# A recommender kernel: one of 32 row gathers of every second tile is fetched by SyncE, row by row

## The chip, the core and the metric

One core of a Trainium2 chip. The metric is the time of one execution on the device, in microseconds, median of several runs. The core's engines work each on an instruction stream of its own: TensorE (PE; its weight loads are PEld), VectorE (DVE), ScalarE (ACT), GpSimd (POOL) and SyncE (SP). They meet at semaphores. SyncE and GpSimd issue DMA transfers, which 16 DMA engines carry out.

## The reference

For 2048 samples with 32 sparse fields each, a row of 64 float32 numbers is looked up in each field's table of 6250 rows. From the 32 rows of a sample come a linear term, the inner products of all pairs of rows, and the outer product of their sum; all three are contracted with weights to 256 numbers, and a small network with two tanh layers gives one number a sample.

```python
emb = tables[jnp.arange(F)[None, :], sparse]
Lz = jnp.einsum('bfe,dfe->bd', emb, Wz) + bz
inner = jnp.einsum('bie,bje->bij', emb, emb)
Lp_inner = jnp.einsum('bij,dij->bd', inner, Wpi) + bpi
s = emb.sum(axis=1)
outer = s[:, :, None] * s[:, None, :]
Lp_outer = jnp.einsum('bij,dij->bd', outer, Wpo) + bpo
L1 = Lz + Lp_inner + Lp_outer + B1
h = jnp.tanh(jnp.concatenate([L1, dense], axis=1) @ W1 + b1)
h = jnp.tanh(h @ W2 + b2)
out = (h @ W3 + b3)[:, 0]
```

A sparse number outside 0 to 6249 is brought into its field's table: a negative one counts from the end, a larger one is cut to the last row.

## The kernel before

The batch is cut into 16 tiles (NT) of 128 samples. The rows of a tile are 128 x 32 = 4096 rows of 256 B, fetched by 32 calls (CALLS) of an indirect DMA on GpSimd (L184). A call fetches 128 rows, one for each partition: partition p holds field p % 32 of the call's sample p // 32. The row numbers for all calls are computed at the start by VectorE (L334 to L339) into `rows_all`; the sums and their semaphores are `first_rows_ready` and `all_rows_ready`.

The 32 calls of a tile fall in four quarters (NQ) of eight (CQ). `emb` has two halves for even and odd tiles. Each quarter has a semaphore `gathered[parity][j]`; the quarter of tile t may overwrite its place once TensorE has transposed that quarter of tile t - 2 (`transposed`, L181). So GpSimd can be nearly two tiles ahead.

For each quarter TensorE makes four transposes into `ps_t` (L193 to L201), VectorE copies them to `embT` (L361) and sums over the fields (L363), TensorE makes 16 Gram products (L211), ScalarE writes `linT` (L452), and VectorE and ScalarE move the Gram blocks (L327). Between the transposes TensorE works off the contractions of the tile before (L228, L237, L246) and its network (L255 to L271), in an order written out by hand in `step` (L276).

When the fourth quarter of a tile is summed, VectorE writes `s_now` and raises `s_ready` (L375). SyncE waits for it (L159), stores the sums twice to DRAM (L161), waits for these stores (L162), and loads them back rotated into `s_rot`, about 1 MB in two transfers (L167). VectorE needs `s_rot` for the pairs product (L381) behind the first quarter of the next tile. SyncE's stream is: the 15 loads of the start (L141 to L155), then this loop over the 16 tiles, then the store of the result (L169). After the last tile the contractions, the network and the store run alone.

Of the kernel before, what the change touches and what calls it, by code (L numbers as in the profile page):

```python
# [5 lines left out]
ALU = mybir.AluOpType  # L6
ACT = mybir.ActivationFunctionType
F32 = mybir.dt.float32
I32 = mybir.dt.int32
AX_X = mybir.AxisListType.X  # L10

P = 128
NQ = 4
DMA_INC = 16


def build_rec(nc, sparse_t, dense_t, tables, wz_t, wpi_t, wpo_a, wpo_b, w1, w2, w3,
              bias_cols, b3, ident, stack2, field_base, out):
    F, V, E = tables.shape
    B = out.shape[0]  # L20
    D1 = w1.shape[1]
# [3 lines left out]
    NT = B // TB  # L25
    SPC = P // F
    CALLS = TB // SPC
    CQ = CALLS // NQ
# [2 lines left out]
    FH = F // 2  # L31
    JW = F // 4
    NR = E // 4 + 1
    DH = D1 // P
    assert E == 64 and F == 32 and DH == 2 and L2 == P and NT % 2 == 0
    rows = tables.rearrange("f v e -> (f v) e")

    with ExitStack() as ctx:  # L38
        def sb(name, shape, dt=F32):
            return ctx.enter_context(nc.sbuf_tensor(name, shape, dt))  # L40
# [4 lines left out]
        def sem(name):  # L45
            return ctx.enter_context(nc.semaphore(name))
# [5 lines left out]
        wpi_sb = sb("wpi_sb", [P, JW, D1])  # L52
        wpo_sb = sb("wpo_sb", [P, NR, D1])
        wpo_mirror = sb("wpo_mirror", [P, NR, D1])
        w1_sb = sb("w1_sb", [P, DH, D1])
        w1_dense = sb("w1_dense", [DD, D1])
        w2_sb = sb("w2_sb", [P, DH, L2])
        w3_sb = sb("w3_sb", [P, 1])
        bias_sb = sb("bias_sb", [P, bias_cols.shape[1]])
        b3_sb = sb("b3_sb", [1, 1])  # L60
        l1_bias = sb("l1_bias", [P, DH])
        l1_half = sb("l1_half", [P, 2, DH])
        dense_sb = sb("dense_sb", [DD, B])
# [5 lines left out]
        bounded = sb("bounded", [P, NT * CALLS])  # L69
        from_end = sb("from_end", [P, NT * CALLS])  # L70
        rows_all = sb("rows_all", [P, NT * CALLS], I32)

        emb = sb("emb", [P, 2, CALLS, E])
        embT = sb("embT", [P, NQ, PQ * P])
# [3 lines left out]
        s_now = sb("s_now", [E, TB])  # L78
        s_rot = sb("s_rot", [P, NR, TB])
        pairs = sb("pairs", [P, NR, TB])  # L80
        l1 = sb("l1", [P, DH, TB])
        h1 = sb("h1", [P, DH, TB])
# [11 lines left out]
        raw_loaded = sem("raw_loaded")  # L94
        raw_rest_loaded = sem("raw_rest_loaded")
        base_loaded = sem("base_loaded")
        id_loaded = sem("id_loaded")
        wz_loaded = sem("wz_loaded")
        wpi_loaded = sem("wpi_loaded")
# [9 lines left out]
        gathered = [[sem(f"gathered{b}{j}") for j in range(NQ)] for b in range(2)]  # L109
        transposed = sem("transposed")  # L110
# [21 lines left out]
        def quarter(t, j):  # L132

            return t * NQ + (j + 1)
# [3 lines left out]
        @block.sync  # L138
        def _(sp):

            sp.dma_start(raw[:, 0:CALLS], sparse_t[:, 0:CALLS]).then_inc(raw_loaded, DMA_INC)  # L141
            sp.dma_start(raw[:, CALLS:], sparse_t[:, CALLS:]).then_inc(raw_rest_loaded, DMA_INC)
            sp.dma_start(id_sb[:], ident).then_inc(id_loaded, DMA_INC)
            sp.dma_start(stack_sb[:], stack2).then_inc(id_loaded, DMA_INC)
            sp.dma_start(bias_sb[:], bias_cols).then_inc(bias_loaded, DMA_INC)
            sp.dma_start(wz_sb[:], wz_t).then_inc(wz_loaded, DMA_INC)
            sp.dma_start(wpi_sb[:], wpi_t).then_inc(wpi_loaded, DMA_INC)
            sp.dma_start(wpo_sb[:], wpo_a).then_inc(wpo_loaded, DMA_INC)
            sp.dma_start(wpo_mirror[:], wpo_b).then_inc(wpo_loaded, DMA_INC)
            sp.dma_start(w1_sb[:], w1[0:D1, :].rearrange("(c p) n -> p c n", p=P)).then_inc(mlp_loaded, DMA_INC)  # L150
            sp.dma_start(w1_dense[:], w1[D1:, :]).then_inc(mlp_loaded, DMA_INC)
            sp.dma_start(w2_sb[:], w2.rearrange("(c p) n -> p c n", p=P)).then_inc(mlp_loaded, DMA_INC)
            sp.dma_start(w3_sb[:], w3).then_inc(mlp_loaded, DMA_INC)
            sp.dma_start(dense_sb[:], dense_t).then_inc(mlp_loaded, DMA_INC)
            sp.dma_start(b3_sb[:], b3.rearrange("(a n) -> a n", a=1)).then_inc(mlp_loaded, DMA_INC)  # L155

            with sp.Fori(0, NT) as t:

                sp.wait_ge(s_ready, t + 1)  # L159
                for h in range(2):  # L160
                    sp.dma_start(s_dram[h * E:(h + 1) * E, :], s_now[:]).then_inc(s_stored, DMA_INC)  # L161
                sp.wait_ge(s_stored, (t + 1) * (2 * DMA_INC))  # L162
                for h in range(2):
                    chunks = NR - h
                    src = bass.AP(tensor=s_dram.tensor, offset=h * TB,
                                  ap=[[TB, E], [2 * TB, chunks], [1, TB]])
                    sp.dma_start(s_rot[h * E:(h + 1) * E, 0:chunks, :], src).then_inc(rot_loaded, DMA_INC)  # L167
            sp.wait_ge(y_ready, 1 + NT)
            sp.dma_start(out.rearrange("(a n) -> a n", a=1), y_sb[:]).then_inc(out_stored, DMA_INC)  # L169
            sp.wait_ge(out_stored, DMA_INC)  # L170

        @block.gpsimd
        def _(pool):
            for t in range(NT):
                for j in range(NQ):
                    if t == 0 and j == 0:
                        pool.wait_ge(first_rows_ready, 1)
                    if t == 1 and j == 0:
                        pool.wait_ge(all_rows_ready, 1)
                    if t >= 2:  # L180
                        pool.wait_ge(transposed, quarter(t - 2, j))  # L181
                    for c in range(j * CQ, (j + 1) * CQ):
                        n = t * CALLS + c
                        nc.gpsimd.indirect_dma_start(  # L184
                            out=emb[:, t % 2, c, :], out_offset=None, in_=rows,
                            in_offset=bass.IndirectOffsetOnAxis(ap=rows_all[:, n:n + 1], axis=0),
                        ).then_inc(gathered[t % 2][j], DMA_INC)

        @block.tensor
        def _(pe):  # L190
            def transposes(t, parity, use, j):

                pe.wait_ge(gathered[parity][j], use * (CQ * DMA_INC))  # L193
                if not (isinstance(t, int) and t == 0 and j == 0):

                    pe.wait_ge(embT_ready, quarter(t, j - 1))
                for k in range(PQ):
                    c = j * CQ + 2 * k
                    mm = nc.tensor.transpose(ps_t[:, k * P:(k + 1) * P],  # L199
                                             emb[:, parity, c:c + 2, :].rearrange("p c e -> p (c e)"), id_sb[:])  # L200
                mm.then_inc(transposed, 1)  # L201
# [38 lines left out]
            def contract_outer(t, lo, hi):  # L240
                if lo == 0:
                    pe.wait_ge(pairs_ready, t + 1)
                for i in range(lo, hi):
                    d, c = divmod(i, NR)
                    k = P if c < NR - 1 else E
# [65 lines left out]
            t, parity = NT - 1, 1  # L311
# [19 lines left out]
        def _(dve):  # L331
            def number_rows(lo, hi):

                nc.vector.tensor_scalar(bounded[:, lo:hi], raw[:, lo:hi], float(-V), float(V - 1),  # L334
                                        ALU.max, ALU.min).then_inc(rows_step, 1)
                nc.vector.tensor_scalar(from_end[:, lo:hi], raw[:, lo:hi], 0.0, float(V),
                                        ALU.is_lt, ALU.mult).then_inc(rows_step, 1)
                dve.wait_ge(rows_step, 2 if lo == 0 else 4)
                return nc.vector.scalar_tensor_tensor(  # L339
                    out=rows_all[:, lo:hi], in0=bounded[:, lo:hi], scalar=base_sb[:, 0:1], in1=from_end[:, lo:hi],  # L340
                    op0=ALU.add, op1=ALU.add)
# [3 lines left out]
            number_rows(0, CALLS).then_inc(first_rows_ready, 1)  # L345
            dve.wait_ge(raw_rest_loaded, DMA_INC)
            number_rows(CALLS, NT * CALLS).then_inc(all_rows_ready, 1)

            dve.wait_ge(bias_loaded, DMA_INC)
            nc.vector.tensor_tensor(l1_half[:, 0, :], bias_sb[:, 0:DH], bias_sb[:, DH:2 * DH],  # L350
# [213 lines left out]
```

## Time and profile before

| | |
|---|---|
| median of 3 runs | 681.14 us (678.55 to 681.37) |
| profiled execution | 680.72 us |
| its span, first to last instruction | 678.9 us |
| busy: TensorE / weight loads | 538.8 us (79%) / 490.0 us (72%) |
| busy: VectorE / ScalarE | 285.0 us (42%) / 326.9 us (48%) |
| busy: GpSimd | 483.9 us (71%), 512 indirect transfers |
| DMA moved | 43.88 MB |

The busy share is the time in which an instruction of the engine ran; the pauses between instructions are not in it, and a TensorE at work counts as busy whatever its granted clock. The chain of waits goes back from the last instruction to what released it, step by step. In the timeline a line is a start, a duration, the engine, the line of the kernel, the operation, what it writes and reads, and in brackets how long the engine had stood and what ended that. "SPq" lines are the instructions by which SyncE issues transfers; their duration is that of the issue, not of the transfer.

### The profile page before, as it was taken

How to read it: one execution, taken by the hardware profiler on the slowest of the kernel's cores; microseconds unless marked ns; L12 is line 12 of the kernel's file. 1: busy time of each engine (PE TensorE's matmuls, PEld its weight loads, DVE VectorE, ACT ScalarE, POOL GpSimd, SP SyncE). 2: the span in 40 equal slices, each digit the busy share in tenths (PEclk: the TensorE clock that was granted, in tenths of full speed). 3: DMA queues.
4: the chain of work that ended last, by engine and by line, in shares of the span. 5: the costliest groups of instructions: out<-in, count | busy, mean ns of one | idle time of the engine just before them, and what ended most of it. 6: DMA issues, size and time to landing. Idle time of an engine off the chain costs nothing.

```text
span 678.9 us, 11273 instructions
## 1 busy us (share of the span) xinstructions
PE 538.8 (79%) x4224; PEld 490.0 (72%) x4224; DVE 285.0 (42%) x754; ACT 326.9 (48%) x842; POOL 483.9 (71%) x516
## 2 busy tenths in 40 slices
PE   0328989797898888788697889888897887887897
PEld 0218878686887778678596878777796786777786
DVE  1355525354343535343354444335443443543430
ACT  0465636554454555444456355445634454553530
POOL 5777777777777777777777777777777777777600
PEclk9999969697887989888897888879889796978978
DMA  8614151321414123141412314141141414114130
GB/s 309 237 28 94 28 94 28 70 51 29 91 27 94 26 61 59 27 93 27 94 25 47 74 27 94 26 95 25 32 89 26 95 25 92 28 31 93 26 69 0
DMA packets 55396, 43.88 MB, mean 65 GB/s; under 512 B 9971, under 2 KB 46659, under 8 KB 54851
## 3 DMA queue, kind: packets, MB, share of 16 engines
q1 hardware_dynamic: 38852, 26.87, 17.1%
q0 software_dynamic: 16384, 16.81, 11.9%
q8 instruction: 8, 0.13, 0.1%
q14 instruction: 8, 0.07, 0.0%
q10 hardware_dynamic: 144, 0.00, 0.0%
HBM read 42.59 MB, written 1.06 MB: 64 GB/s over the span
## 4 chain that ended last, share of the span: by engine, by line
POOL 71%; issue 23%; PE 4%; DMA 1%; ACT 1%; DVE 0%; POOLq 0%; DVEq 0%
POOL emb L184 71%; PE ps_l L228 1%; PE ps_l L246 1%; PE ps_l L237 1%; ACT linT L452 0%; DMA emb<-tables,rows_all 0%; DMA raw<-sparse_t 0%; PE ps_mlp L258 0%; PE ps_mlp L265 0%; POOLq L38 0%; PE ps_mlp L271 0%; PE ps_mlp L255 0%; ACT h L467 0%; PE ps_s L220 0%; DVE embT L361 0%
## 5 line engine op out<-in xcount | busy, mean ns | idle before, releaser
L184 POOL DMA_INDIRECT emb<-tables,rows_all x512 | 483.7, 945 | 159.2 <-issue 155.7
L452 ACT COPY linT<-embT 64x256 f32<-64x256 f32 x256 | 162.7, 635 | 276.7 <-DVE embT L361 274.4
L361 DVE COPY embT<-ps_t 128x512 f32<-128x512 f32 x64 | 44.3, 692 | 272.5 <-PE ps_t L199 272.4
L327 ACT COPY gram<-ps_g 32x64 f32<-32x64 f32 x512 | 136.4, 266 | 39.9 <-PE ps_g L211 33.5
L327 DVE COPY gram<-ps_g 32x64 f32<-32x64 f32 x512 | 135.4, 264 | 38.1 <-PE ps_g L211 31.7
L246 PE MATMUL ps_l<-pairs,wpo_sb 128*128 128x128 f32 (+1 forms) x1088 | 147.7, 294 | 0.0
L228 PE MATMUL ps_l<-linT,wz_sb 128*128 128x128 f32 x1024 | 146.9, 312 | 0.1
L228 PEld LDWEIGHTS ps_l<-linT,wz_sb 128*128 128x128 f32 x1024 | 142.8, 227 | 3.3 <-issue 2.5
L246 PEld LDWEIGHTS ps_l<-pairs,wpo_sb 128*128 128x128 f32 (+1 forms) x1088 | 138.3, 205 | 7.6
L199 PE MATMUL ps_t<-id_sb,emb 128*128 128x128 f32 x256 | 49.3, 324 | 100.7 <-DMA emb<-tables,rows_all 100.6
L199 PEld LDWEIGHTS ps_t<-id_sb,emb 128*128 128x128 f32 x256 | 32.7, 161 | 109.5 <-DMA emb<-tables,rows_all 67.9
L211 PE MATMUL ps_g<-embT 64*128 64x128 f32 x1024 | 90.7, 319 | 17.5 <-DVE embT L361 17.3
L211 PEld LDWEIGHTS ps_g<-embT 64*128 64x128 f32 x1024 | 77.1, 218 | 26.4 <-DVE embT L361 23.5
L237 PE MATMUL ps_l<-gram,wpi_sb 128*128 128x128 f32 x512 | 63.8, 278 | 0.0
L237 PEld LDWEIGHTS ps_l<-gram,wpi_sb 128*128 128x128 f32 x512 | 59.6, 192 | 1.8
L363 DVE TENSOR_REDUCE s_half<-embT 128x16 f32<-128x512 f32 x64 | 43.9, 686 | 2.2
L381 DVE TENSOR_TENSOR pairs<-ps_s,s_rot 128x2048 f32<-128x2048 f32 x16 | 36.5, 2282 | 7.7 <-DMA s_rot<-s_scratch 7.7
L390 DVE TENSOR_SCALAR l<-ps_l,l_bias 128x128 f32<-128x128 f32 x32 | 9.7, 346 | 55.6 <-PE ps_l L246 55.6
L258 PE MATMUL ps_mlp<-l,w_sb 128*128 128x128 f32 x128 | 22.9, 302 | 0.0
L271 PE MATMUL ps_mlp<-h,w_sb 128*1 128x128 f32 x32 | 8.3, 356 | 17.7 <-ACT h L467 17.7
L462 ACT ACTIVATE h<-ps_mlp,bias_sb 128x128 f32<-128x128 f32 x32 | 10.0, 364 | 22.4 <-PE ps_mlp L258 22.0
L258 PEld LDWEIGHTS ps_mlp<-l,w_sb 128*128 128x128 f32 x128 | 16.7, 190 | 3.9
(27 smaller groups left out, 108.4 us busy)
## 6 DMA issues: line engine op xcount, KB each, us to landing
s_rot<-s_scratch SPq DMA_DIRECT2D x16, 544.0 KB
emb<-tables,rows_all POOLq DMA_INDIRECT x512, 2.4
s_rot<-s_scratch SPq DMA_DIRECT2D x16, 512.0 KB
wpo_sb<-wpo_a SPq DMA_DIRECT2D x1, 2176.0 KB, 16.3
wpo_mirror<-wpo_b SPq DMA_DIRECT2D x1, 2176.0 KB, 21.7
wz_sb<-wz_t SPq DMA_DIRECT2D x1, 2048.0 KB, 8.6
wpi_sb<-wpi_t SPq DMA_DIRECT2D x1, 1024.0 KB, 10.7
s_scratch<-s_now SPq DMA_DIRECT2D x32, 32.0 KB
```

Of the source, the lines that this page charges most:

```text
L184: nc.gpsimd.indirect_dma_start(out=emb[:, t % 2, c, :], out_offset=None, in_=rows, in_offset=bass.IndirectOffsetOnAxis(ap=rows_all[:, n:n ...
L199: mm = nc.tensor.transpose(ps_t[:, k * P:(k + 1) * P], emb[:, parity, c:c + 2, :].rearrange("p c e -> p (c e)"), id_sb[:])
L211: mm = nc.tensor.matmul(ps_g[:, j % 2, h * PQ + k, :], x, x, start=True, stop=True)
L228: nc.tensor.matmul(ps_l1[:, d, :], wz_sb[:, f, d * P:(d + 1) * P], linT[:, parity, f, :], start=(i == 0), stop=False)
L237: nc.tensor.matmul(ps_l1[:, d, :], wpi_sb[:, j, d * P:(d + 1) * P], gram[:, parity, j, :], start=False, stop=False)
L246: mm = nc.tensor.matmul(ps_l1[:, d, :], wpo_sb[0:k, c, d * P:(d + 1) * P], pairs[0:k, c, :], start=False, stop=(i == DH * NR - 1))
L258: mm = nc.tensor.matmul(ps_mlp[:, m, :], w1_sb[:, k, m * P:(m + 1) * P], l1[:, k, :], start=False, stop=(k == DH - 1))
L327: last = copy(dst, src)
L361: nc.vector.tensor_copy(embT[:, j, :], ps_t[:]).then_inc(embT_ready, 1)
L363: nc.vector.reduce_sum(s_half[:, j, :], embT[:, j, :].rearrange("p (s f) -> p s f", f=F), AX_X).then_inc(sum_ready, 1)
L381: nc.vector.tensor_tensor(pairs[:, 0:NR - 1, :], ps_s[:, 0:TB].unsqueeze(1).to_broadcast([P, NR - 1, TB]), s_rot[:, 0:NR - 1, :], ALU.mult)
L452: last = nc.scalar.copy(linT[g * E:(g + 1) * E, parity, :, c0:c0 + SQ], src)
```

## The change

In every odd tile the last of the 32 calls (call 31, `ROW_C`) is left out of GpSimd's list, so GpSimd makes 8 x 31 + 8 x 32 = 504 gathers. SyncE fetches its 128 rows, each by a transfer of its own of 256 B from `tables` to one partition of `emb`. The row numbers of these eight calls lie in eight partitions of a small tensor (`sp_rows`), computed by VectorE like the others from two added inputs. SyncE reads four of them at a time into registers and then issues four transfers. SyncE's loop over tiles is written out over eight pairs of tiles: the rows for the odd tile 2u + 1 are issued once TensorE has transposed the last quarter of tile 2u - 1; 4 of them between the stores and the rotated load of tile 2u - 1, 76 behind that load, then the stores of the sums of tile 2u, 4 rows, its rotated load, and 44 rows. All 128 rows raise one semaphore; SyncE waits for it and raises `sp_call_here`, for which TensorE waits before the last transposes of an odd tile, besides the seven gathers of the quarter.

```diff
             sp.dma_start(raw[:, CALLS:], sparse_t[:, CALLS:]).then_inc(raw_rest_loaded, DMA_INC)
+            sp.dma_start(sp_raw[:], sparse_row).then_inc(sp_raw_loaded, DMA_INC)
+            sp.dma_start(sp_base[:], base_row).then_inc(sp_raw_loaded, DMA_INC)
             sp.dma_start(id_sb[:], ident).then_inc(id_loaded, DMA_INC)
...
-            with sp.Fori(0, NT) as t:
+            def fetch_rows(u, lo, hi):
+
+                for g in range(lo, hi, 4):
+                    _, numbers = nc.values_load_multi_w_load_instructions(
+                        sp_rows[u:u + 1, g:g + 4], engines=[sp.engine], min_val=0, max_val=F * V - 1,
+                        skip_runtime_bounds_check_because="each number was bounded to its field's rows on the chip")
+                    for p, number in enumerate(numbers, start=g):
+                        sp.dma_start(emb[p:p + 1, 1, ROW_C, :], rows[bass.ds(number, 1), :]
+                                     ).then_inc(sp_row_landed[u], DMA_INC)
+
+            def store_sums(t):
 
                 sp.wait_ge(s_ready, t + 1)
                 for h in range(2):
                     sp.dma_start(s_dram[h * E:(h + 1) * E, :], s_now[:]).then_inc(s_stored, DMA_INC)
+
+            def load_rotated(t):
+
                 sp.wait_ge(s_stored, (t + 1) * (2 * DMA_INC))
...
+            sp.wait_ge(sp_rows_ready, 1)
+            for u in range(NU):
+                if u > 0:
+                    sp.wait_ge(sp_row_landed[u - 1], P * DMA_INC)
+                    sp.sem_inc(sp_call_here, 1)
+                    store_sums(2 * u - 1)
+                    sp.wait_ge(transposed, quarter(2 * u - 1, NQ - 1))
+                    fetch_rows(u, 0, AFTER)
+                    load_rotated(2 * u - 1)
+                    fetch_rows(u, AFTER, LATE)
+                else:
+                    fetch_rows(u, 0, LATE)
+                store_sums(2 * u)
+                fetch_rows(u, LATE, LATE + AFTER)
+                load_rotated(2 * u)
+                fetch_rows(u, LATE + AFTER, P)
+            sp.wait_ge(sp_row_landed[NU - 1], P * DMA_INC)
+            sp.sem_inc(sp_call_here, 1)
+            store_sums(NT - 1)
+            load_rotated(NT - 1)
...
                         n = t * CALLS + c
+                        if t % 2 == 1 and c == ROW_C:
+                            continue
...
-                pe.wait_ge(gathered[parity][j], use * (CQ * DMA_INC))
+                calls = CQ - 1 if parity == 1 and j == NQ - 1 else CQ
+                pe.wait_ge(gathered[parity][j], use * (calls * DMA_INC))
+                if parity == 1 and j == NQ - 1:
+                    pe.wait_ge(sp_call_here, use)
...
+            dve.wait_ge(sp_raw_loaded, 2 * DMA_INC)
+            nc.vector.tensor_scalar(sp_bounded[:], sp_raw[:], float(-V), float(V - 1),
+                                    ALU.max, ALU.min).then_inc(sp_rows_step, 1)
...
+            nc.vector.tensor_tensor(sp_rows[:], sp_field_row[:], sp_base[:], ALU.add).then_inc(sp_rows_ready, 1)
```

Here `LATE` is 80, `AFTER` 4, `NU` 8 (the pairs of tiles), `ROW_C` 31.

## Rows read from the trace of the kernel before

**Rows 1.** The page's chain of work that ended last, shares by engine.
```profile
POOL 71%; issue 23%; PE 4%; DMA 1%; ACT 1%; DVE 0%; POOLq 0%; DVEq 0%
```

**Rows 2.** One line's instructions, L184: durations ns min/median/max, and idle before them.
```profile
L184 POOL DMA_INDIRECT emb<-tables,rows_all x512: 940/945/1082, 4.0 to 642.4; - x171
...
  issue: 155.7, 511
```

**Rows 3.** Busy time by stage: one tile, and the start. Last: clock, DMA share, GB/s.
```profile
167.73:207.69 39.96, 33.27 (x276) 30.48 (x272) 17.41 (x48) 20.28 (x53) 30.21 (x33) 0.91 0.29 55
...
10.00:50.00 40.00, 10.66 (x64) 8.21 (x64) 14.68 (x37) 17.34 (x42) 30.25 (x33) 1.00 0.52 181
```

**Rows 4.** Waits from 80 to 642 us: total us, times, longest.
```profile
PE ps_t L199 <- DMA emb<-tables,rows_all: 70.4, 40, 3.6
```

**Rows 5.** Timeline of the end, 640 to 679 us.
```profile
642.37 0.94 POOL L184 DMA_INDIRECT emb<-tables,rows_all  x1 [0.30 <-issue]
...
644.79 0.66 PE L199 MATMUL ps_t<-id_sb,emb 128*128 128x128 f32 x4 [2.40 <-DMA emb<-tables,rows_all]
...
647.35 1.12 SPq L161 DMA_DIRECT2D s_scratch<-s_now  x2
...
649.78 1.38 SPq L167 DMA_DIRECT2D s_rot<-s_scratch  x2
...
657.47 2.29 DVE L381 TENSOR_TENSOR pairs<-ps_s,s_rot 128x2048 f32<-128x2048 f32 x1 [6.94 <-DMA s_rot<-s_scratch]
```

**Rows 6.** Waits of SyncE's queue, whole span: total us, times, longest.
```profile
SPq L161 <- DVE s_now L375: 572.0, 16, 43.6
```

**Rows 7.** Timeline of SyncE at the start: issues of the first loads, six of 15.
```profile
0.74 0.42 SPq L141 DMA_DIRECT2D raw<-sparse_t  x1
1.23 0.41 SPq L142 DMA_DIRECT2D raw<-sparse_t  x1
1.68 0.42 SPq L143 DMA_DIRECT2D id_sb<-ident  x1
...
2.75 0.58 SPq L145 DMA_DIRECT2D bias_sb<-bias_cols  x1
...
7.55 2.82 SPq L154 DMA_DIRECT2D dense_sb<-dense_t  x1
10.42 0.36 SPq L155 DMA_DIRECT2D b_sb<-b  x1
```

**Rows 8.** Timeline of the start: ScalarE on one column, first transposes and their copy.
```profile
4.68 0.20 ACT L496 ACTIVATE tanh_warm<-id_sb 128x1 f32<-128x1 f32 x1 [2.24 <-DMA stack_sb<-stack]
...
20.52 1.08 PE L199 MATMUL ps_t<-id_sb,emb 128*128 128x128 f32 x4 [20.52 <-DMA emb<-tables,rows_all]
...
21.64 0.69 DVE L361 COPY embT<-ps_t 128x512 f32<-128x512 f32 x1 [15.82 <-PE ps_t L199]
```

**Rows 9.** One line's instruction, L169, the store of the result: duration ns.
```profile
L169 SPq DMA_DIRECT2D out<-y_sb x1: 252/252/252, 677.1 to 677.1; - x1
```

**Rows 10.** Timeline of SyncE and VectorE in the loop, 160 to 215 us.
```profile
167.99 1.12 SPq L161 DMA_DIRECT2D s_scratch<-s_now  x2
...
170.44 1.43 SPq L167 DMA_DIRECT2D s_rot<-s_scratch  x2
...
181.76 2.28 DVE L381 TENSOR_TENSOR pairs<-ps_s,s_rot 128x2048 f32<-128x2048 f32 x1
...
207.66 1.12 SPq L161 DMA_DIRECT2D s_scratch<-s_now  x2
```

**Rows 11.** The small load of the field bases: issue to landing.
```profile
DMA to landing us min/median/max: 2.1/2.1/2.1
```

**Rows 12.** Instructions on s_rot: SyncE's loads (ns), and who waited for them.
```profile
L167 SPq DMA_DIRECT2D s_rot<-s_scratch x32: 617/680/1492, 57.1 to 650.4; - x32
...
  DVE pairs L381: 7.7, 2
```

More of the change, by code:

```diff
@@ L17, in build_rec @@
 def build_rec(nc, sparse_t, dense_t, tables, wz_t, wpi_t, wpo_a, wpo_b, w1, w2, w3,
-              bias_cols, b3, ident, stack2, field_base, out):
+              bias_cols, b3, ident, stack2, field_base, sparse_row, base_row, out):
     F, V, E = tables.shape
@@ L33, in build_rec @@
     NR = E // 4 + 1
+    NU = NT // 2
+    ROW_C = CALLS - 1
+    LATE, AFTER = 80, 4
     DH = D1 // P
@@ L71, in build_rec @@
         rows_all = sb("rows_all", [P, NT * CALLS], I32)
+        sp_raw = sb("sp_raw", [NU, P], I32)
+        sp_base = sb("sp_base", [NU, P])
+        sp_bounded = sb("sp_bounded", [NU, P])
+        sp_from_end = sb("sp_from_end", [NU, P])
+        sp_field_row = sb("sp_field_row", [NU, P])
+        sp_rows = sb("sp_rows", [NU, P], I32)
         emb = sb("emb", [P, 2, CALLS, E])
@@ L96, in build_rec @@
         base_loaded = sem("base_loaded")
+        sp_raw_loaded = sem("sp_raw_loaded")
+        sp_rows_step = sem("sp_rows_step")
+        sp_rows_ready = sem("sp_rows_ready")
+        sp_row_landed = [sem(f"sp_row_landed{u}") for u in range(NU)]
+        sp_call_here = sem("sp_call_here")
         id_loaded = sem("id_loaded")
@@ L347, in _ @@
             number_rows(CALLS, NT * CALLS).then_inc(all_rows_ready, 1)
+            dve.wait_ge(sp_raw_loaded, 2 * DMA_INC)
+            nc.vector.tensor_scalar(sp_bounded[:], sp_raw[:], float(-V), float(V - 1),
+                                    ALU.max, ALU.min).then_inc(sp_rows_step, 1)
+            nc.vector.tensor_scalar(sp_from_end[:], sp_raw[:], 0.0, float(V),
+                                    ALU.is_lt, ALU.mult).then_inc(sp_rows_step, 1)
+            dve.wait_ge(sp_rows_step, 2)
+            nc.vector.tensor_tensor(sp_field_row[:], sp_bounded[:], sp_from_end[:], ALU.add).then_inc(sp_rows_step, 1)
+            dve.wait_ge(sp_rows_step, 3)
+            nc.vector.tensor_tensor(sp_rows[:], sp_field_row[:], sp_base[:], ALU.add).then_inc(sp_rows_ready, 1)
             dve.wait_ge(bias_loaded, DMA_INC)
@@ L535 @@
     sparse = sparse.transpose(4, 5, 0, 1, 3, 2).reshape(P, -1)
+    calls = B // (P // F)
+    per_tile = calls // (B // P)
+    sparse_row = sparse[:, 2 * per_tile - 1::2 * per_tile].T
+    base_row = np.broadcast_to((np.arange(P) % F * V).astype(np.float32), sparse_row.shape)
     wz = a["wz"].reshape(D1, 2, F // 2, E).transpose(1, 3, 2, 0).reshape(P, F // 2, D1)
@@ L555 @@
         "field_base": (np.arange(P) % F * V).astype(np.float32).reshape(P, 1),
+        "sparse_row": sparse_row, "base_row": base_row,
     }
```

## The prediction

> **What bounds the kernel now.** I read the chain of waits first. GpSimd's gathers at L184 hold 71% of it and "issue" 23%, TensorE 4% [rows 1]. "Issue" is the pause between two gathers: 155.7 us over 511 pauses, so 0.30 us each, and in them GpSimd waits for nobody [rows 2]. The gathers run from 4.0 to 642.4 us [rows 2], so the period of one is (642.37 - 3.97) / 511 = 1.249 us, and a tile of 32 takes 40.0 us. That the others only follow is seen in one such tile: in 39.96 us TensorE is busy 33.27, ScalarE 20.28, VectorE 17.41 [rows 3]. Between 80 and 642 us TensorE waits 70.4 us for gathered rows, over 14 tiles 5.0 us a tile [rows 4]. After the last gather there is a fixed tail: its rows let TensorE go at 644.79 and the span ends at 678.9 [rows 5], 34.1 us. So the time is 4.0 + 512 periods + landing + tail, and 1.8 us outside the span (680.7 against 678.9; the median of the runs is 681.14, 0.4 above this execution).
>
> SyncE is the engine that gets the work. At present it waits 572.0 us in all for the sums [rows 6]: it has much time, but it would use it for 1024 transfers.
>
> **What is removed.** Eight gathers: 8 x 1.249 = 10.0 us off GpSimd, all on the path, since every pause before a gather is issue. A pair of tiles then takes 63 x 1.249 = 78.7 us on GpSimd in place of 79.9. TensorE's 5.0 us of waiting a tile goes down by some 0.6 and stays above nothing, so TensorE doesn't take over. GpSimd's own wait (for the transposes two tiles back) ends a whole tile early and hides any small lag. The bytes are the same, 1024 x 256 B = 0.26 MB moved from one queue to another; beside 43.9 MB I take that at nothing.
>
> **What is added ahead of the loop.** Two more loads on SyncE (0.41 to 0.6 us each with 0.05 to 0.07 us between issues [rows 7]) push the 13 loads behind them by about 1 us. The first of these that anyone needs is the identity, at 20.52 us [rows 8], when the first quarter's gathers have landed, so nothing is paid. VectorE gets a wait for these loads and four small operations; queued behind it are the bias sums and the first copy of a quarter, which starts at 21.64 us [rows 8], some 15 us after the loads would have landed. Cost 0; with that cover gone 1 us once.
>
> **What is added in the loop: the cost c of one row on SyncE.** This is what decides. Each row needs its own transfer instruction, its part in a register load (one load of four numbers for four rows), and the arithmetic that makes an address of the number.
> - Transfer: the nearest are the two in the trace that touch one partition: the store of the result, 0.252 us on a quiet queue [rows 9], and the load of b3, 0.356 us behind a backlog [rows 7]. Transfers of 64 and more partitions take 0.41 to 0.58 [rows 7]. I take 0.25, as in the loop the queue is mostly quiet; ends 0.25 and 0.36.
> - Pause to the next instruction: 0.05 (1.23 - 0.74 - 0.42 = 0.07; 1.68 - 1.23 - 0.41 = 0.04) [rows 7].
> - Address arithmetic: not in any view. One sequencer instruction costs at least a pause, 0.05; the dearest pause between two instructions of one engine is GpSimd's 0.30 [rows 2]. I take 0.08, a pause and a little, for one short instruction.
> - Register load of four numbers: not in the trace. It is one access to a line of SBUF. Below: ScalarE's operation on one column, 0.20 us [rows 8]. Above: a whole transfer of one number for each partition with its landing, 2.1 us [rows 11]. I take 0.36, the nearest instruction that moves one number (the b3 load), so 0.09 a row; ends 0.05 and 0.53.
> Sum: c = 0.25 + 0.05 + 0.08 + 0.09 = **0.47 us**; ends 0.40 and 1.24.
>
> The page "DMA: Bandwidth & Descriptors" of the Trainium skill ("Latency and other measured facts") gives a floor of about 600 ns for a load of registers, and "Runtime: NRT & Kernel Launch" ("Instruction fetch mechanics") about 200 ns for each register. An estimate from these is 0.15 or 0.20 us a row for the load in place of 0.09, c = 0.53 or 0.58. No row here shows such a load.
>
> **SyncE's cycle.** In a pair of tiles SyncE does things one after the other, and with row 127 of a pair begins a serial stretch that no row fills: the last row lands and TensorE starts (by the tail: 644.79 less the last gather's end at 643.3, 1.5 us), from the transposes to the store of the sums 647.35 - 644.79 = 2.56 us [rows 5]. Then two stores, 1.15 us, twice a pair, and two rotated loads, 1.4 to 1.6 us, twice a pair [rows 10]. Together 1.5 + 2.6 + 2.3 + 3.0 = 9.4 us. (The wait for the stores, 2.45 us from the start of a store to the rotated load [rows 10], is filled by the four rows placed there, 1.9 us; 0.2 us is over.) With 128 rows: 9.4 + 128 x 0.47 = **69.6 us against GpSimd's 78.7**. 9 us are spare, so the row call is there before GpSimd's last gather and costs the path nothing. Break-even is c = (78.7 - 9.4) / 128 = 0.54.
>
> A second date: 80 rows lie ahead of the even tile's sums. From one store to the end of them 1.15 + 1.45 + 80 x 0.47 = 40.2 us, and the sums come 207.66 - 167.99 = 39.7 us apart [rows 10]. So the store is late by about 0.5 us. Behind it waits the pairs product on VectorE: in the loop the rotated load is issued at 170.44 and the product starts at 181.76 [rows 10]; in the tail, one of the two times that it waits for the load [rows 12], it began 7.7 us after its issue (657.47 - 649.78) [rows 5]. So the load is there 3.6 us early, and only c above 0.51 uses that up; then 5.0 us of TensorE's waiting a tile still cover it.
>
> **Sum.** 680.7 - 10.0 = 670.7 us for the profiled execution, and 0.4 more for the median: **671 us**.
>
> **Rivals.**
> 1. SyncE becomes the bound. Point: c above 0.54, hardly 15% above my value, and two of its terms have no row. SyncE starts at about 12 us, so the span is 12 + 1024c + 8 x 2.6 + 7 x 6.8 + 1.6 + 34.1 = 116 + 1024c and the time 118 + 1024c; slower than before from c = 0.55. There are two ways into it.
> (a) The transfers are dear: each at b3's 0.36, c = 0.58, **712 us**. For it: the b3 load, and one stall of 2.82 us behind a backlog, the dense load [rows 7]; the rotated loads make such a backlog twice a pair. Against: of the 32 rotated loads the median issue takes 0.68 and the dearest 1.49 us [rows 12], and half of them stand right behind another. Chance 0.13.
> (b) The register load is dear: if it holds SyncE as long as a gather holds GpSimd, 0.94 us [rows 2], it is 0.235 a row, c = 0.615 and **748 us**. For it: it is a round trip that SyncE must wait out, and the round trips in the trace take 2 us. Against: that is with a DMA's descriptors and landing. Chance 0.15. The register figures of the two pages of the Trainium skill named above would end at 661 and 712 us by this formula; the first is under GpSimd's bound, so 671.
> 2. The gain is eaten. Late rotated loads (c of 0.51 to 0.54) push VectorE, then TensorE, so far that tiles lag behind the gathers, or rows behind the rotated load's packets land late: TensorE's slack of 10 us a pair would have to go. Up to 10 us back, 675 to 681. Against: the slack of [rows 4]. Chance 0.05, with c at break-even in it.
> 3. The row transfers disturb GpSimd's gathers. A gather takes 0.94 us in the median and as its least, beside the bulk loads of the start too (period 1.25 at 5 to 20 us with the DMA engines over half busy) [rows 2, 3]. Nothing suggests it; 1% on the period would be 6 us, time 677. Counted in the forecast's case.
>
> **Chances.** Forecast 0.67 (rival 3 within it), rival 2 0.05, rival 1 0.28. The range goes from 668.5 (three runs spread by 2.8 us) to 725: 0.67 + 0.05 + most of the 0.13 of (a), about 0.8. The cases are lopsided: if SyncE keeps its pace all lies within 668.5 and 677. A measurement here tells about 0.5% (3.4 us) from no change. Faster by more than that 0.67, within it 0.05, slower 0.28.
>
> **What would show it.** Right: GpSimd has 504 gathers at 1.25 us, the last one starting near 632.4; its pauses are issue; SyncE's row transfers at about 0.25 us, rows 0.47 apart with the load; SyncE still waits some 9 us a pair for the last sums; VectorE's pairs product hardly waits for s_rot; the tail is 34 us. Wrong: the last transposes of odd tiles wait for SyncE's transfer and not for gathers; GpSimd stops for transposes two tiles back; rows more than 0.54 us apart; a transfer behind a rotated load that takes a microsecond or more. What makes the forecast wrong is first the price of the register load or of the transfer, then a queue that holds SyncE up.

## The result, and the profile after

The changed kernel takes 718.62 us in the median (713.93 to 719.76), against 680.7 before: a ratio of 1.055, 95% interval 1.050 to 1.060. It is 38 us slower, where 10 us faster was forecast. The profiled execution took 719.76 us, its span is 717.9.

The page of the changed kernel, its busy times and its chain that ended last. L180 issues the row transfers, L176 is the register load, L236 the gather.

```profile
PE 502.3 (70%) x4224; PEld 461.8 (64%) x4224; DVE 286.8 (40%) x758; ACT 326.4 (45%) x842; POOL 476.3 (66%) x508
...
SPq 49%; PE 21%; issue 14%; DMA 8%; DVE 7%; ACT 1%; DVEq 0%
SPq L180 29%; SPq L176 14%; PE ps_l L301 12%; DMA s_rot<-s_scratch 8%; PE ps_g L266 3%; DVE pairs L445 3%; SPq L187 2%; SPq L196 2%; DVE gram L382 2%; PE ps_mlp L313 2%; DVE embT L425 2%; PE ps_t L254 1%; PE ps_mlp L310 1%; PE ps_l L283 1%; DVE s_half L427 1%
```

GpSimd had 71% of the chain before [rows 1] and is not in it any more; SyncE's queue has 49%. Yet GpSimd did what was asked. Its line in the changed kernel (durations in ns, first and last start, who waited):

```profile
L236 POOL DMA_INDIRECT emb<-tables,rows_all x504: 940/945/1077, 3.9 to 632.4; - x168
...
  PE ps_t L254: 29.1, 4
```

504 gathers, each as long as before [rows 2], the last one at 632.4, ten microseconds earlier. But TensorE waits for them four times in all. The rest of the program ends 85 us behind the last gather, in place of 36.5.

SyncE's two new lines, and its waits (total us, times, longest):

```profile
L176 SPq TENSOR_LOAD <-sp_rows x256: 463/557/850, 11.4 to 682.0; - x128
```
```profile
L180 SPq FUSED_REGOPS  x1024: 37/37/51, 12.0 to 684.2; - x171
L180 SPq MOVE emb<-tables x1024: 29/29/42, 12.1 to 684.3; - x171
L180 SPq DMA_DIRECT2D emb<-tables x1024: 224/225/1267, 12.2 to 684.3; - x171
```
```profile
SPq L187 <- DVE s_now L439: 25.5, 8, 4.2
...
SPq L202 <- DMA emb<-tables: 7.3, 7, 1.2
```

SyncE waited 572.0 us for sums before [rows 6]; now 25.5, 3.2 us a pair. It is at work nearly all the time. One pair of tiles in the timeline of its queue, from the store of the odd sums (L187) to the next:

```profile
182.62 1.14 SPq L187 DMA_DIRECT2D s_scratch<-s_now  x2
184.79 1.51 SPq L180 DMA_DIRECT2D emb<-tables  x4
186.35 1.39 SPq L196 DMA_DIRECT2D s_rot<-s_scratch  x2
188.69 42.84 SPq L180 DMA_DIRECT2D emb<-tables  x76
231.58 1.13 SPq L187 DMA_DIRECT2D s_scratch<-s_now  x2
233.77 1.51 SPq L180 DMA_DIRECT2D emb<-tables  x4
235.33 1.50 SPq L196 DMA_DIRECT2D s_rot<-s_scratch  x2
237.78 25.06 SPq L180 DMA_DIRECT2D emb<-tables  x44
...
267.56 1.14 SPq L187 DMA_DIRECT2D s_scratch<-s_now  x2
```

A pair takes 267.56 - 182.62 = 84.9 us, against GpSimd's 78.7. The time between the stores and the rotated loads that goes to rows, register loads and pauses included, is 2.54 + 43.79 + 2.57 + 26.01 = 74.9 us (186.30 - 183.76; 231.53 - 187.74; 235.28 - 232.71; 262.84 - 236.83), so **0.585 us a row**, where 0.47 was forecast and 0.54 was the break-even. The formula of rival 1 with this price gives 118 + 1024 x 0.585 = 717 us; the execution took 719.8.

What follows from it on the other engines, in the chain of waits of the changed kernel between 182 and 270 us (start, us, what):

```profile
235.33 0.63 SPq L196
236.01 7.75 DMA s_rot<-s_scratch
243.79 2.29 DVE pairs L445
248.38 0.70 DVE embT L425
249.13 2.08 PE ps_g L266 x16
251.21 6.66 PE ps_l L301 x36
...
265.63 0.70 DVE embT L425
266.35 0.70 DVE s_half L427
267.56 0.50 SPq L187
```

VectorE had written the even tile's sums 16.5 us before SyncE's stores at 231.58, for SyncE was still at its 80 rows:

```profile
214.66 0.41 DVE L439 COPY s_now<-s_half 64x64 f32<-64x64 f32 x2
```

So the rotated load is late, VectorE stands at the pairs product (153.9 us in all, 7.7 before [rows 12]), and the rest of the tile comes behind it. The store at 267.56 waits for this chain, the last row having been issued at 262.84. Whether this second path ("late sums" or "two halves" in the expectations) or SyncE's own work ("pace") makes the cycle was the question for the runs.

### The profile page after: what moved, and what is told of

Read it like the earlier page. It is cut to its first block, busy times and chain, and to the rows that moved or that the text cites. A ratio compares the mean times of both kernels' runs of the same rounds, so it can differ in the third digit from the quotient of the medians.

```text
span 717.9 us, 14551 instructions
## 1 busy us (share of the span) xinstructions
PE 502.3 (70%) x4224; PEld 461.8 (64%) x4224; DVE 286.8 (40%) x758; ACT 326.4 (45%) x842; POOL 476.3 (66%) x508
## 3 DMA queue, kind: packets, MB, share of 16 engines
HBM read 42.60 MB, written 1.06 MB: 61 GB/s over the span
## 4 chain that ended last, share of the span: by engine, by line
SPq 49%; PE 21%; issue 14%; DMA 8%; DVE 7%; ACT 1%; DVEq 0%
SPq L180 29%; SPq L176 14%; PE ps_l L301 12%; DMA s_rot<-s_scratch 8%; PE ps_g L266 3%; DVE pairs L445 3%; SPq L187 2%; SPq L196 2%; DVE gram L382 2%; PE ps_mlp L313 2%; DVE embT L425 2%; PE ps_t L254 1%; PE ps_mlp L310 1%; PE ps_l L283 1%; DVE s_half L427 1%
## 5 line engine op out<-in xcount | busy, mean ns | idle before, releaser
L236 POOL DMA_INDIRECT emb<-tables,rows_all x504 | 476.1, 945 | 156.8 <-issue 152.1
L266 PE MATMUL ps_g<-embT 64*128 64x128 f32 x1024 | 88.9, 315 | 151.1 <-DVE embT L425 151.1
L266 PEld LDWEIGHTS ps_g<-embT 64*128 64x128 f32 x1024 | 75.3, 214 | 159.2 <-DVE embT L425 155.7
L301 PE MATMUL ps_l<-pairs,wpo_sb 128*128 128x128 f32 (+1 forms) x1088 | 151.4, 299 | 0.0
L301 PEld LDWEIGHTS ps_l<-pairs,wpo_sb 128*128 128x128 f32 (+1 forms) x1088 | 141.4, 209 | 8.5 <-issue 2.0
L283 PE MATMUL ps_l<-linT,wz_sb 128*128 128x128 f32 x1024 | 128.3, 287 | 0.1
L283 PEld LDWEIGHTS ps_l<-linT,wz_sb 128*128 128x128 f32 x1024 | 124.0, 202 | 2.2 <-ACT linT L516 0.4
L445 DVE TENSOR_TENSOR pairs<-ps_s,s_rot 128x2048 f32<-128x2048 f32 x16 | 36.7, 2292 | 153.9 <-DMA s_rot<-s_scratch 153.9
L254 PE MATMUL ps_t<-id_sb,emb 128*128 128x128 f32 x256 | 40.5, 283 | 30.3 <-DMA emb<-tables,rows_all 29.1
L254 PEld LDWEIGHTS ps_t<-id_sb,emb 128*128 128x128 f32 x256 | 30.9, 146 | 31.6 <-issue 21.9
L326 PE MATMUL ps_mlp<-h,w_sb 128*1 128x128 f32 x32 | 6.3, 278 | 24.0 <-ACT h L531 24.0
```

The lines of the kernel that those rows point to most:

```text
L236: nc.gpsimd.indirect_dma_start(out=emb[:, t % 2, c, :], out_offset=None, in_=rows, in_offset=bass.IndirectOffsetOnAxis(ap=rows_all[:, n:n ...
L254: mm = nc.tensor.transpose(ps_t[:, k * P:(k + 1) * P], emb[:, parity, c:c + 2, :].rearrange("p c e -> p (c e)"), id_sb[:])
L266: mm = nc.tensor.matmul(ps_g[:, j % 2, h * PQ + k, :], x, x, start=True, stop=True)
L283: nc.tensor.matmul(ps_l1[:, d, :], wz_sb[:, f, d * P:(d + 1) * P], linT[:, parity, f, :], start=(i == 0), stop=False)
L301: mm = nc.tensor.matmul(ps_l1[:, d, :], wpo_sb[0:k, c, d * P:(d + 1) * P], pairs[0:k, c, :], start=False, stop=(i == DH * NR - 1))
L445: nc.vector.tensor_tensor(pairs[:, 0:NR - 1, :], ps_s[:, 0:TB].unsqueeze(1).to_broadcast([P, NR - 1, TB]), s_rot[:, 0:NR - 1, :], ALU.mult)
```

## The experiments

**Is the gain there at all?** One transfer of fixed rows in place of 128 addressed ones, with SyncE's wait for the landing adapted:

```diff
-                for g in range(lo, hi, 4):
-                    ...
+                if lo == 0:
+                    sp.dma_start(emb[:, 1, ROW_C, :], rows[0:P, :]).then_inc(sp_row_landed[u], DMA_INC)
```

> SyncE fetches the 128 rows of call 31 of an odd tile by one transfer of fixed rows (0 to 127 of the tables), in place of 128 transfers addressed by registers; the rows are thus not the ones that the numbers name. All waits and the 504 gathers stay. Theory 'pace' (SyncE's instructions for 128 rows make a cycle of 82 to 85 us against GpSimd's 78.7): nothing of that is left, so the forecast of the prediction must come out, 680.7 - 10.0 = 671 us, GpSimd bound. Theory 'structure' (the new waits and the lost queue order cost by themselves, whoever brings the rows): well above 671, 690 or more.

Measured 670.04 us, ratio 0.985 (0.983 to 0.987). The forecast's 671 is what this structure gives when SyncE has the time; GpSimd has the chain again:

```profile
POOL 71%; issue 23%; PE 4%; DMA 1%; ACT 1%; DVE 0%; POOLq 0%; DVEq 0%
```

**Half as many rows.** Call 31 by SyncE in every fourth tile only, with the waits adapted to it.

```diff
+                if u % 2 == 1:
+                    return
...
-                        if t % 2 == 1 and c == ROW_C:
+                        if t % 4 == 1 and c == ROW_C:
```

> SyncE fetches call 31 of every fourth tile only; in the other odd tiles GpSimd makes it as before, 508 gathers. Theory 'pace': in four tiles GpSimd needs 158.7 us and SyncE about 84 + 12 us, so GpSimd bounds again and the time is 680.7 - 4 x 1.249 = 675.7. Theory 'late sums': in the pairs with rows the rotated load of the even tile comes as late as now (about 8 us), so a part of it stays, 690 or more.

Measured 676.03 us, ratio 0.993 (0.990 to 0.995): four gathers' worth of gain, to 0.3 us. In the pairs with rows the sums are late here too (VectorE waits 51.4 us for `s_rot`), and the pairs without rows make it good. So the lateness costs nothing here, where the next pair has time to spare.

**Rows from ahead of the even sums to behind them.**

```diff
-    LATE, AFTER = 80, 4
+    LATE, AFTER = 72, 4
```

> LATE is 72 in place of 80: eight rows move from ahead of the even tile's sums to behind its rotated load. Theory 'pace': SyncE's total work is the same, and it waits only about 3 us a pair for the sums of the odd tile, of which 1 us is left over its own landing; about 1 us a pair is gained, 8 us, 711. Theory 'late sums' (the 80 rows make the even tile's sums and its rotated load late, VectorE stands 17 to 19 us a pair at the pairs product, and the chain behind it sets the cycle): the sums go out 8 x 0.575 = 4.6 us earlier a pair, 37 us in all, 682.

Measured 719.92 us, ratio 1.058 (1.056 to 1.060), no better than 718.62. Its waits against those of the changed kernel (153.9 and 1.1 in the same two places):

```profile
DVE pairs L445 <- DMA s_rot<-s_scratch: 111.6, 15, 14.4
...
PE ps_t L254 <- issue: 32.9, 8, 5.2
```

VectorE's wait fell by 42 us, and TensorE got one of 4.1 us a pair ahead of the last transposes of odd tiles. The view puts it down to "issue", as it does not show the semaphore that SyncE raises for its call; the times of one pair tell what it is:

```profile
234.01 29.16 SPq L180 DMA_DIRECT2D emb<-tables  x52
```
```profile
264.23 1.09 PE L254 MATMUL ps_t<-id_sb,emb 128*128 128x128 f32 x4 [4.60 <-issue]
```

SyncE's last row is issued by 263.17, and TensorE, which had stood for 4.6 us, goes on 1.06 us later: it waits for SyncE's call. SyncE's own work is the bound; the small gain of 1 us a pair that I expected as well is not there.

**The register load.** Up to 16 numbers in one load:

```diff
-                for g in range(lo, hi, 4):
+                for g in range(lo, hi, 16):
                     _, numbers = nc.values_load_multi_w_load_instructions(
-                        sp_rows[u:u + 1, g:g + 4], engines=[sp.engine], min_val=0, max_val=F * V - 1,
+                        sp_rows[u:u + 1, g:min(g + 16, hi)], engines=[sp.engine], min_val=0, max_val=F * V - 1,
```

> SyncE reads up to 16 row numbers in one register load in place of 4 (at the places of 4 rows, 4); 18 loads a pair of tiles at most in place of 32, the rest is the same. If a load has a fixed price of 0.56 us, a row costs 0.41 + 0.05 = 0.46 us in place of 0.56, SyncE's cycle falls to about 70 us, under GpSimd's 78.7: 671 us. If a load is paid by the register (0.14 us each), nothing changes: 718.

Measured 672.23 us, ratio 0.987 (0.985 to 0.990). One edit at the load turns the change from 38 us slower to 8.6 us faster. SyncE's load line in this kernel:

```profile
L176 SPq TENSOR_LOAD <-sp_rows x79: 747/1231/1422, 11.6 to 630.2; - x79
```

16 numbers cost 1.23 us, 0.08 a row; four cost 0.557, 0.14 a row. SyncE is off the bound by little, though. Its queue still leads the chain, and the pairs last about 78.5 us by its odd stores, level with GpSimd's 78.7:

```profile
SPq 46%; PE 23%; issue 14%; DMA 9%; DVE 8%; ACT 1%; DVEq 0%
```

(The expectation said at most 18 loads a pair; there are 10 in a pair and 79 in all.)

**The loads left out altogether.** Four numbers are loaded once, ahead of the loop:

```diff
+            _, numbers = nc.values_load_multi_w_load_instructions(
+                sp_rows[0:1, 0:4], engines=[sp.engine], min_val=0, max_val=F * V - 1, ...
...
                 for g in range(lo, hi, 4):
-                    _, numbers = nc.values_load_multi_w_load_instructions(...
```

> SyncE loads four row numbers into registers once, ahead of its loop, and every group of four rows uses these four: the 255 other register loads are gone, the rows are not the ones wanted. 1024 register-addressed transfers and all waits stay. If the register loads (0.56 us for four) are what puts SyncE over GpSimd, a row costs 0.41 us, SyncE's cycle is 9.4 + 53 = 63 us, the even sums go out on time and the time is GpSimd's with 504 gathers: 670. If the transfers themselves or their landing are too much, it stays near 718.

Measured 670.46 us, ratio 0.985 (0.983 to 0.987): 1024 register-addressed transfers fit beside GpSimd. The edit took more than was meant, since an address once computed is kept: `FUSED_REGOPS` x4 in place of x1024, so a row fell to 0.34 us (76 rows in 25.73) and not to 0.41.

```profile
L177 SPq MOVE emb<-tables x1024: 29/29/38, 12.0 to 618.2; - x171
L177 SPq DMA_DIRECT2D emb<-tables x1024: 224/225/1470, 12.1 to 618.3; - x171
L177 SPq FUSED_REGOPS  x4: 37/37/51, 11.9 to 14.5; - x4
```

**Between the two: loads of 8**, with 80 and with 64 rows ahead of the even sums (the same edit with 8; `LATE` 80 or 64).

> Up to 8 row numbers in one register load, LATE 80. From the loads of 4 (0.557 us) and of 16 (1.231 us) a load costs 0.33 + 0.056 a register, so one of 8 some 0.78 us; a row then costs about 0.53 us with the small stalls. Theory 'pace': SyncE's own cycle is 9.4 + 128 x 0.53 = 77 us, under GpSimd's 78.7, so 671. Theory 'two halves' (a pair lasts at least the time from the odd to the even sums, in which 80 rows lie, plus some 35 us of the chain rotated load, pairs product, rest of the tile): 45.2 + 35.1 = 80.3 us, 8 x 1.6 = 13 above it, 685.

> As the kernel with loads of 8, but with 64 rows ahead of the even tile's sums in place of 80. Theory 'pace': no change against it, 671. Theory 'two halves': the first half falls by 16 x 0.53 = 8.5 us to 36.7, the second grows to 40.2 by rows, 77 in all, so GpSimd bounds: 671, against 685 with 80 rows.

With 80 rows 689.59 us, ratio 1.011 (1.007 to 1.015); with 64 rows 676.59 us, ratio 0.994 (0.992 to 0.996). SyncE's own work is the same, and 13 us hang on its order. The two stores of one pair and the next, in the kernel with loads of 8 and 80 rows:

```profile
174.04 1.14 SPq L187 DMA_DIRECT2D s_scratch<-s_now  x2
...
219.36 1.14 SPq L187 DMA_DIRECT2D s_scratch<-s_now  x2
...
226.01 22.18 SPq L180 DMA_DIRECT2D emb<-tables  x44
254.17 1.14 SPq L187 DMA_DIRECT2D s_scratch<-s_now  x2
```

45.3 us from odd to even sums, filled with 80 rows, and 34.8 from even to odd, with SyncE's last row issued at 248.2, 6.0 us ahead of the store, where landing and transposes need some 4.1: 80.1 a pair, as the second theory had it (80.3; 685 expected, 690 measured). So the late sums are a bound of their own, of 80 rows plus some 35 us. In the changed kernel the two bounds lie side by side (49.0 + 36.0 there), which is why moving eight rows gave nothing. With 64 rows 676.6 is above the 671 expected. A pair takes 253.15 - 174.56 = 78.6 us by SyncE's own work, where I had reckoned 77, but that is no more than GpSimd's 78.7. The rest lies in the start, in this kernel's timeline:

```profile
12.31 38.79 SPq L180 DMA_DIRECT2D emb<-tables  x64
55.49 1.13 SPq L187 DMA_DIRECT2D s_scratch<-s_now  x2
...
96.42 1.14 SPq L187 DMA_DIRECT2D s_scratch<-s_now  x2
...
644.64 1.14 SPq L187 DMA_DIRECT2D s_scratch<-s_now  x2
```

SyncE has issued its first 64 rows by 51.10 and stands until 55.49 for the first tile's sums. The first odd sums go out at 96.42, against 86.57 in the kernel with one transfer, and with SyncE hardly faster than GpSimd (78.3 us a pair in the mean) most of this lag is still there at the end: 644.64 against 637.13.

**Fewer numbers in a load.** Loads of two:

> Two row numbers in one register load in place of four, all else as in the changed kernel. A load is 0.33 + 2 x 0.056 = 0.44 us, so a row costs 0.41 + 0.24 + 0.02 = 0.66 to 0.67 us. Theory 'pace': the time follows the formula of the prediction, 118 + 1024 x 0.665 = 799 us. If something else than SyncE's instructions set the 718 us (the landing of the rows, the DMA engines), the time moves much less than 0.1 x 1024.

Measured 959.42 us (ratio 1.408, 1.402 to 1.413), far above the 799 expected. The load of two numbers is dearer than that of four:

```profile
L176 SPq TENSOR_LOAD <-sp_rows x512: 634/732/1020, 11.1 to 924.3; - x171
```

The formula stands nevertheless: in this kernel's timeline a pair lasts 357.17 - 242.57 = 114.6 us, of which 105.0 go to 128 rows, 0.82 us each, and 118 + 1024 x 0.82 = 958 us, where the execution took 961.9. I had drawn the load's price as a straight line through 4 and 16 numbers, and it isn't one below 4.

**What stands ahead of a load.** Two loads right behind one another, then the rows of both:

```diff
+                for first in range(lo, hi, 8):
+                    numbers = []
+                    for g in range(first, min(first + 8, hi), 4):
+                        numbers += nc.values_load_multi_w_load_instructions(
+                            sp_rows[u:u + 1, g:g + 4], ...)[1]
```

> Two register loads of four numbers one right behind the other, then eight rows; number of loads and registers as in the changed kernel. If a load pays for the transfer issued just ahead of it, the second of two is much shorter than 0.56 us (0.3 or less), a row costs 0.52 us and the time is near that with loads of 8, 690. If a load costs 0.56 us by itself, 718.

> Two register loads of two numbers right behind one another, then four rows. Loads of two took 0.73 us each between rows, more than loads of four. If that comes from the transfer ahead, the second of two is shorter than 0.5 us and the time is well under the 959 us with single loads of two, 850 or less. If a load of two numbers is dear by itself, both take 0.73 us and the time stays at 959.

Two loads of four: 698.8 us (ratio 1.027, 1.025 to 1.029). Two loads of two: 886.36 us, from one execution. The two kernels' load lines, first with four numbers, then with two:

```profile
L178 SPq TENSOR_LOAD <-sp_rows x256: 299/552/850, 11.2 to 659.8; - x128
```
```profile
L178 SPq TENSOR_LOAD <-sp_rows x512: 472/562/1017, 11.3 to 848.3; - x171
```

The least is that of a load which follows a load, 0.30 and 0.47 us; one that follows a transfer's issue takes 0.55 and 0.73. So a load takes some 0.25 us more behind a transfer's issue than behind another load, with two numbers and with four; by what mechanism isn't shown. In the changed kernel what stands ahead matters too: behind a rotated load it took 0.74 us. Four numbers are still cheaper than two in either place (0.30 against 0.47); why, no run here shows. 886 us is above the 850 that I had set for this theory, by that second part. 698.8 is above the 690 expected, and the late sums can account for it: with 80 rows ahead of the even sums the first half lasts 304.81 - 258.43 = 46.4 us in this kernel and the second 258.43 - 222.74 = 35.7, together 82.1 against GpSimd's 78.7, which makes 8 x 3.4 = 27 us above 671. No run with fewer rows ahead was made of it, so this is argued and not shown.

**The best of these.** Loads of 16 and 64 rows ahead of the even sums:

> Loads of up to 16 numbers and 64 rows ahead of the even sums. Both theories: GpSimd bounds with 504 gathers; with 80 rows the two halves made 78.6 us, just GpSimd's time, and the end lay 41 us behind the last gather in place of 36.5. With 64 rows the sums are on time and the end falls back to 36.5 us: 632.1 + 36.5 + 1.8 = 670.4. If the rest of the VectorE waits costs nothing now, 672 as with 80 rows.

Measured 671.36 us, ratio 0.985 (0.983 to 0.987). VectorE's wait for `s_rot` is down to 20.2 us from 100.0 with 80 rows. GpSimd has the chain again, with 62%. This kernel is 1.5% faster than the kernel before and within 1.3 us of the kernel with one transfer.

## Why the prediction failed, step by step

- **What bounds the kernel before, and the worth of a gather** (10.0 us for eight): right. 670.04, 670.46 and 671.36 us are the forecast's 671, once SyncE keeps up; every fourth tile gives half.
- **The cost of one row**: the step that failed. The register load of four numbers was taken at 0.36 us, by the load of b3, the nearest row; it measured 0.557 in the median, 0.14 a row, and 0.74 us behind a rotated load. The row that I chose is the issue of a transfer, another instruction, and says nothing of a load's price. Pause and address arithmetic, 0.13 in the sum, measured 0.18: two instructions of 37 and 29 ns, each with a pause of its own, where I had put one. The transfer, 0.25 in the sum, measured 0.225, and 0.27 where it follows a load. Together 0.563 in a quiet stretch (a group of four rows every 2.25 us), 0.585 over a pair, the dearer loads behind stores and rotated loads among the rest. Load and arithmetic were each some 0.05 too low: without either of the two excesses the measured 0.585 would be about 0.53, just under the break-even. So SyncE's cycle was 84.9 us and not 69.6, and the 9 us that the prediction held spare were not there.

  The page "DMA: Bandwidth & Descriptors" of the Trainium skill ("Latency and other measured facts") has a floor of about 600 ns for such a load. The trace's median of 557 is near it, but the loads of four behind another load took 299 at the least, so here it is no floor. The prediction's estimate from it, 0.15 us a row, was nearer than my 0.09, though by itself it too gave 671 us. The page "Runtime: NRT & Kernel Launch" of the Trainium skill ("Instruction fetch mechanics") gives its 200 ns a register for loads from HBM, and the prediction carried them over to a load from SBUF. They are not seen here: from 4 to 8 and to 16 numbers it is 0.057 us for each further one.
- **SyncE's cycle of 9.4 us beside the rows**: right in size, 84.9 - 74.9 = 10.0 with 1 us of waiting in it. The formula 118 + 1024c came within 4 us in the profiled executions far above the break-even: 717 for 719.8, 958 for 961.9. Near the break-even of 0.54 it is too low, since it leaves out the wait for the first tile's sums and the late sums: loads of 8 with 64 rows ahead, about 0.54 us a row, took 676.2.
- **The second date**: the cover failed. "Then 5.0 us of TensorE's waiting a tile still cover it" counts TensorE's slack of 5.0 us as there anew for every tile, whatever the tile before used of it. But the cycle closes on itself through SyncE: 80 rows, store, rotated load, pairs product, the tile's rest, store. TensorE's slack shortens its second half, from even to odd sums, to about 35 us from 40 and no more, so the first half may be some 43.7 us long and not longer. Loads of 8 with 80 rows (45.3 us) show it alone. In the changed kernel it lies within about 1 us of SyncE's own work, and the price of the rows explains the time without it.
- **Rival 1** is what came, between its two prices of 712 and 748 us, through the mechanism of (b), the dear register load, at 0.14 us a row where (b) had 0.235. The arithmetic, which neither (a) nor (b) named, added as much. Both terms without a row lay above my value, and neither was given its weight: a margin of 0.07 us on a price that is paid 1024 times, with two unseen parts in it, doesn't carry a chance of 0.67.
- **Rival 2**: not seen with `LATE` 80 as such, but its late rotated loads are the 13 us between 676.6 and 689.6 with loads of 8. **Rival 3**: no; the gathers kept 945 ns.
- The signs named beforehand: 504 gathers with the last at 632.4, as said; transfers of about 0.25 us, at 0.225. SyncE's 9 us of waiting a pair, VectorE hardly waiting for `s_rot`, and the gathers being what TensorE waits for, all three wrong together. Of the signs against it, rows more than 0.54 us apart came. GpSimd stopped for transposes for 1.2 us in all, and of the 1024 row transfers the dearest issue took 1.27 us, so rival 1 (a), dear transfers, is not what came. The range held the time, by its far end.

## What to carry to other kernels

Work moved to an idle engine costs that engine's instructions one after the other, and what counts is its cycle against the bound's, not its idle time before. When the price of a new instruction is in no row and the margin is small, take it from several sides and let the chance follow the margin; and batch such an instruction first, since most of its price may be fixed. A queue that also serves others in order has dates: what stands ahead of each date has to fit, besides the whole.

## What the runs showed of the hardware that was not expected

- A register load from SBUF on SyncE takes 0.557 us for 4 numbers, 0.786 for 8, 1.231 for 16, and 0.732 for 2 (medians). Directly behind another load it is about 0.25 us shorter than behind a transfer's issue (0.30 for 4, 0.47 for 2).
- A register-addressed transfer of 256 B to one partition holds SyncE for 0.225 us, and 0.41 with its address arithmetic and pauses; 1024 of them change nothing for the gathers on GpSimd (945 ns before and after). The last one has landed about 1 us behind its issue (7.3 us of waiting, 7 times).
